# Placing the batch jobs of TensorE: two at a time behind the value matmuls

### What does this kernel compute?

```python
x = x + attn_a(layernorm(x))      # Wq, Wk, Wv, Wo with biases, causal, ALiBi
x = x + ffn(layernorm(x))         # 8 experts, top 2, gelu, for the first 1024 token rows
x = x + attn_b(layernorm(x))      # W_KQV, W_O, causal, RoPE
x = x + ffn(layernorm(x))

def attn(x):
    q, k, v = heads(x @ Wq.T), heads(x @ Wk.T), heads(x @ Wv.T)
    s = q @ k.T / 4 + bias_or_causal_mask
    return (softmax(s) @ v) @ Wo.T
def ffn(xf):
    h = gelu(ragged_dot(xf[tok], w1)); ys = ragged_dot(h, w2)
    return zeros.at[tok].add(ys * flat_w[order][:, None]) + bias
```

### What does the change do?

Jobs get their rounds from `batch_jobs`. Jobs of TensorE go in pairs to rounds with `t % 4 == 2`, so to every second group, except rounds 34 and 6 of a pair, where the `c` jobs are. Within a group, TensorE does its jobs behind the value matmuls instead of between the two heads' scores of the second round, ScalarE behind the group's last exponential and the copies of the accumulator, and the ring's order follows. The loads, norms, RoPE steps and stores are placed relative to the new rounds.

```diff
-def front(f):
-    for c in range(NQ):
-        at = 60 * c
-        out += [(max(0, at - 40), ("ld", f, c, 0)), (at + 1, ("cs", f, c, 0))]
-        out += [(at + 3 + i, ("ln", f, c, i)) for i in range(NEWTON + 3)]
-        out += [(at + 10 + 2 * i, ("xt", f, c, i)) for i in range(CH)]
-        for u in range(4):
-            t = at + 18 + 6 * u
-            out += [(t, ("qk", f, c, 2 * u)), (t + 2, ("qk", f, c, 2 * u + 1)),
-                    (t + 4, ("sw", f, c, u)), (t + 5, ("sp", f, c, u)), (t + 11, ("st", f, c, u))]
-        out += [(at + 42 + 2 * i, ("v", f, c, i)) for i in range(CH)]
...
+NO_JOB = (C_HI, C_LO)
+def slots_from(t, n):
+    found = []
+    while len(found) < n:
+        if t % 4 == 2 and t % STEPS not in NO_JOB:
+            found += [t, t]
+        t += 1
+    return found[:n]
+def batch_jobs(beta):
+    f = beta + 1 if beta + 1 < NB else None
+    r = beta - 1 if beta > 0 else None
+    out, loaded, xt_from = [], 0, 14
+    if r is not None:
+        out += [(8, ("rl", r, 0, 0)), (24, ("rc", r, 0, 0)), (25, ("rs", r, 0, 0))]
+    for c in range(NQ + 1):
+        norm = f is not None and c < NQ
+        proj = r is not None and c > 0
+        at = slots_from(xt_from, 20 if norm and proj else 16)
+        y_pos = (6, 8, 11, 13) if norm else (6, 8, 10, 12)
+        y_at = [at[k] for k in y_pos if proj]
+        if norm:
+            rest = [t for k, t in enumerate(at) if not (proj and k in y_pos)]
+            xt, turn = rest[:CH], rest[CH:]
+            out += [(loaded, ("ld", f, c, 0)), (xt[CH - 1], ("cs", f, c, 0))]
+            out += [(loaded + 7 + i, ("ln", f, c, i)) for i in range(NEWTON + 3)]
+            out += [(xt[i], ("xt", f, c, i)) for i in range(CH)]
+            for u in range(4):
+                q0, q1, v = turn[3 * u:3 * u + 3]
+                out += [(q0, ("qk", f, c, 2 * u)), (q1, ("qk", f, c, 2 * u + 1)), (v, ("v", f, c, u)),
+                        (q1 + 2, ("sw", f, c, u)), (q1 + 3, ("sp", f, c, u)), (q1 + 10, ("st", f, c, u))]
+            loaded = xt[CH - 1] + 2
+        if proj:
+            done = y_at[CH - 1] + 3
+            out += [(y_at[0] - 24, ("bl", r, c - 1, 0)), (y_at[0] - 14, ("bm", r, c - 1, 0))]
+            for i in range(CH):
+                out += [(y_at[i], ("y", r, c - 1, i)), (y_at[i] + 2, ("ba", r, c - 1, i))]
+            if routed(r, c - 1):
+                out += [(done, ("fn", r, c - 1, 0))]
+            out += [(done + 1, ("bs", r, c - 1, 0))]
+        xt_from = at[-1] + 1 if norm else at[0] + 60
...
 def ring_uses():
         for n in range(0, STEPS, 2):
-            seq += [("s", g, n, 0), ("s", g, n, 1), ("s", g, n + 1, 0)]
+            seq += [("s", g, n, 0), ("s", g, n, 1), ("s", g, n + 1, 0), ("s", g, n + 1, 1)]
             seq += [j for j in JOBS[g][n] if j[0] in RING_JOBS]
-            seq.append(("s", g, n + 1, 1))
...
 # ScalarE
                     exp_block(g, n + 1, 0)
-                    for j in JOBS[g][n]:
-                        job(*j)
                     exp_block(g, n + 1, 1)
                     if n + 1 == LATE_EVAC and g % (NG // 2):
                         acc_evac(g - 1, 0)
                     for qt, at in EVAC_STEP.items():
                         if n + 1 == at:
                             acc_evac(g, qt)
+                    for j in JOBS[g][n]:
+                        job(*j)
...
 # TensorE
                     score(g, n + 1, (0,))
-                    for j in JOBS[g][n]:
-                        job(*j)
                     if g + 1 < NG:
                         unit(g + 1, n + 1)
                     score(g, n + 1, (1,))
                     if n:
                         times_v(g, n // 2 - 1)
                     elif g % (NG // 2):
                         times_v(g - 1, GROUPS - 1)
+                    for j in JOBS[g][n]:
+                        job(*j)
```

More of the change, by code:

```diff
@@ L69 @@
 C_HI, C_LO = 34, 6
-def front(f):
-    out = []
-    for c in range(NQ):
-        at = 60 * c
-        out += [(max(0, at - 40), ("ld", f, c, 0)), (at + 1, ("cs", f, c, 0))]
-        out += [(at + 3 + i, ("ln", f, c, i)) for i in range(NEWTON + 3)]
-        out += [(at + 10 + 2 * i, ("xt", f, c, i)) for i in range(CH)]
-        for u in range(4):
-            t = at + 18 + 6 * u
-            out += [(t, ("qk", f, c, 2 * u)), (t + 2, ("qk", f, c, 2 * u + 1)),
-                    (t + 4, ("sw", f, c, u)), (t + 5, ("sp", f, c, u)), (t + 11, ("st", f, c, u))]
-        out += [(at + 42 + 2 * i, ("v", f, c, i)) for i in range(CH)]
-    return out
@@ L117, in jobs_of @@
     beta, p = divmod(g, PAIRS)
-    timed = (front(beta + 1) if beta + 1 < NB else []) + (back(beta - 1) if beta else [])
-    for t, job in sorted(timed, key=lambda x: x[0]):
-        if t // STEPS == p:
+    for t, job in sorted(batch_jobs(beta), key=lambda x: x[0]):
+        if min(t // STEPS, PAIRS - 1) == p:
             steps[t % STEPS].append(job)
@@ L135 @@
 JOBS = [jobs_of(g) for g in range(NG)]
-BEFORE = in_order(front(0))
-AFTER = in_order(back(NB - 1))
+BEFORE = in_order(batch_jobs(-1))
+AFTER = in_order(batch_jobs(NB))
 AFTER_AT = {i: [] for i in range(2, ETILES)}
```

### What did one profiled run look like?

One profiled execution on the slowest core, in us unless ns is written; L12 is line 12 of the kernel. 1 busy time (PEld: TensorE's weight loads), 2 busy tenths in 40 slices (PEclk: granted clock), 3 DMA queues, 4 the chain that ended last, 5 costly groups with the idle time before them and its releaser, 6 DMA issues.

```text
span 4979.1 us, 106866 instructions
## 1 busy us (share of the span) xinstructions
PE 4528.5 (91%) x41345; PEld 2590.5 (52%) x41345; DVE 2987.3 (60%) x3987; ACT 2877.8 (58%) x6419; POOL 813.5 (16%) x832
## 2 busy tenths in 40 slices
PE   4899999999999988999989999999999999899876
PEld 3454555555555544556855555555555555454565
DVE  3776676667666766663045667666776677675000
ACT  2466666667666655564235657666666667567211
POOL 3000001110111033220022320232122220100012
PEclk8899999999999998999978989999999999899798
DMA  6122223222332233234533322333233232220443
GB/s 164 42 57 51 50 65 78 71 68 45 79 77 67 57 87 92 70 75 129 188 108 79 92 67 52 80 99 93 45 89 86 77 74 53 63 56 22 138 158 126
DMA packets 238771, 406.97 MB, mean 82 GB/s; under 512 B 29324, under 2 KB 153484, under 8 KB 225164
## 3 DMA queue, kind: packets, MB, share of 16 engines
q1 hardware_dynamic: 235192, 391.76, 30.8%
q0 software_dynamic: 3072, 8.39, 0.5%
HBM read 264.25 MB, written 121.50 MB: 77 GB/s over the span
## 4 chain that ended last, share of the span: by engine, by line
PE 75%; ACT 8%; DVE 8%; issue 5%; DMA 3%; SPq 1%; POOL 1%; another core or an unknown queue 0%; ACTq 0%; DVEq 0%; POOLq 0%
PE ps_acc L810 23%; PE ps_r L761 19%; PE ps_p L784 10%; ACT probs L655 8%; PE ps_r L847 5%; DVE part_max L1009 4%; PE ps_r L894 4%; PE ps_p L883 4%; PE ps_r L851 3%; PE ps_r L855 2%; PE ps_r L767 2%; PE ps_p L790 1%; PE ps_r L841 1%; DMA hid_f<-rows_by_expert 1%; DVE stats L955 1%
## 5 line engine op out<-in xcount | busy, mean ns | idle before, releaser
L1009 DVE TENSOR_REDUCE part_max<-ps_p 128x2 f32<-128x1024 f32 (+3 forms) x2560 | 2658.2, 1063 | 1304.2 <-PE ps_p L784 841.6
L655 ACT ACTIVATE probs<-ps_r 128x512 f32<-128x512 f32 (+3 forms) x5120 | 2403.1, 535 | 1286.8 <-PE ps_r L761 647.0
L761 PE MATMUL ps_r<-q_stack,k_stack 54*128 54x512 f32 (+3 forms) x5120 | 1652.5, 444 | 36.0 <-ACT probs L655 13.3
L810 PE MATMUL ps_acc<-probs,v_head 128*17 128x256 f32 x18432 | 1344.0, 381 | 0.0
L784 PE MATMUL ps_p<-k_stack,q_stack 52*128 52x512 f32 (+3 forms) x5120 | 1146.6, 428 | 108.2 <-DVE part_max L1009 83.3
L761 PEld LDWEIGHTS ps_r<-q_stack,k_stack 54*128 54x128 f32 x5120 | 735.9, 190 | 686.1 <-ACT probs L655 491.3
L784 PEld LDWEIGHTS ps_p<-k_stack,q_stack 52*128 52x128 f32 x5120 | 573.9, 192 | 381.3 <-DVE part_max L1009 253.0
L810 PEld LDWEIGHTS ps_acc<-probs,v_head 128*17 128x17 f32 x18432 | 469.1, 98 | 515.2 <-ACT probs L655 100.1
L767 PE MATMUL ps_r<-id,mk 64*128 64x64 bf16 x4096 | 365.7, 199 | 0.0
L847 PE MATMUL ps_r<-xT,wqkv 128*128 128x256 f32 x1024 | 294.3, 416 | 46.6 <-ACT probs L655 40.0
L790 PE MATMUL ps_p<-id,mk 64*128 64x64 bf16 x4096 | 306.7, 200 | 0.0
(11 more groups left out here) (90 smaller groups left out, 2141.7 us busy)
## 6 DMA issues: line engine op xcount, KB each, us to landing
probs<-w_dram SPq DMA_DIRECT2D x60, 1024.0 KB, 8.2
q_stack<-parts SPq DMA_DIRECT2D x384, 128.0 KB
k_stack<-parts SPq DMA_DIRECT2D x384, 128.0 KB
parts<-pa SPq DMA_DIRECT2D x128, 256.0 KB, 2.5
parts<-pb SPq DMA_DIRECT2D x128, 256.0 KB, 3.3
o_sums<-acc_sb SPq DMA_DIRECT2D x1024, 17.0 KB
bk<-o_sums SPq DMA_DIRECT2D x64, 256.0 KB
bk<-recips SPq DMA_DIRECT2D x64, 256.0 KB
```

Source lines behind the costliest of these rows:

```text
L655: act.activation(probs[:, at % PBUF, u, 0:QW - q0], block_bank(g, n, u)[:, q0:QW], ACT.Exp)\
L761: mm[u] = pe.matmul(block_bank(g, n, u)[:, q0:QW], ks[s][r, kb * P:(kb + 1) * P], qs[s][r, qt * QW + q0:(qt + 1) * QW], start=True, stop=True)
L810: mm = pe.matmul(ps_acc[tile:tile + DH + 1, first:e % 2 * D + D], v_head[:, beta % 2, kb, 2 * p + u, :], probs[:, at % PBUF, u, lo - q0:to ...
L1009: dve.tensor_reduce(part_max[:, :, qb, kc], ps_p[:, p1_banks(g, n), 0:w], AX_X, ALU.max)\
```

### How fast was the old version?

| | |
|---|---|
| median of 3 runs | 5016.95 us (5013.16 to 5027.32) |
| profiled execution | 4980.91 us, span 4979.1 us |
| TensorE busy (PE) | 4528.5 us, 91% |
| VectorE busy (DVE) | 2987.3 us, 60% |
| ScalarE busy (ACT) | 2877.8 us, 58% |
| GpSimd busy (POOL) | 813.5 us, 16% |
| mean granted TensorE clock | 0.951 |

### What was predicted before the run?

TensorE, busy for 91% of the span, was taken to bound the kernel. From 5017 us, 115 us of jobs' waits were taken off and 10 us of delayed reductions added: 4912 us, range 4865 to 4980.

### Did it help?

The edit saved 5.7% of the run time.

The changed kernel takes 4730.57 us (median of 4 runs, 4722.12 to 4738.59) beside 5015.06 us of the kernel before (4 runs, 5001.03 to 5027.32): ratio 0.9433, 95% interval 0.9403 to 0.9464. The profiled execution of the changed kernel took 4727.35 us. Of seven later runs of the kernel before, two (5028.39 and 5040.11 us) were in a slower state and are left out where times are compared.

What follows compares the result with a forecast made beforehand.

Steps and rivals of the forecast that it cites:

- The waits for a score to be read: TensorE's jobs waiting for ScalarE to read a group's first score: 147.5 us in 480 waits, some four fifths (115 us) to go.
- 10 us would come back on the units: Reductions delayed by layernorm steps on VectorE, already holding TensorE for 83.3 us, would grow by an eighth, 10 us.
- the matmuls stay the same; the change moves the jobs: On TensorE, busy for 91% of the span, the matmuls were taken as unchanged, with only the jobs moved.
- The way to the other side: Pairs of jobs (2.3 us) starve VectorE and ScalarE; waits on reductions outgrow the gain, some 5050 us; slower: chance 0.06.

### Why was the prediction wrong?

**The direction was right, the size was not.** The forecast was 4912 us, 103 us faster; the kernel came to 4730.57 us, 284 us faster (ratio 0.9433, 0.9403 to 0.9464).

**The main cause.** TensorE works through groups of two rounds: it computes scores, which ScalarE reads from a ring of three banks, and units, the next pair's scores, which VectorE reads from other banks. A job of TensorE stood in the middle of its group, ahead of the second unit and the last score. Moved behind the group's value matmuls, a projection job (`qk`, `v` or `y`, four matmuls) costs its own length, 1.06 us, in place of 1.29 to 1.51 us. With this move alone, the jobs' rounds left as they were, the kernel took 4775.78 us beside 4996.4 us of the kernel before, 221 us less. Two traces of these kernels at nearly the same granted clock (0.950 and 0.951) are 203.6 us apart.

**The waits for a score to be read: right in sum.** It was said that the jobs' waits for a bank, 147.5 us, would go by four fifths (about 115 us) and that 10 us would come back on the units. All 147.5 us went, and 33.7 us came back: 23.3 us in waits of units for VectorE and 10.4 us in waits of scores for ScalarE. One of the 480 waits, 13.3 us where the second layer's attention starts, was of another kind: with the jobs moved, a wait of 13.6 us stood ahead of a score there. Both terms were too small, and it is luck that they nearly cancel. TensorE's idle time fell by 118.5 us over the two traces, near the 105 us of the sum.

**The step that failed: "the matmuls stay the same; the change moves the jobs".** The sum took only idle time and put the change of TensorE's busy time at nothing. It fell by 135.3 us, with the same 41345 matmuls. The traces of the five kernels split as follows (us):

| kernel | span | TensorE idle | TensorE busy | granted clock |
|---|---|---|---|---|
| before | 4979.1 | 450.6 | 4528.5 | 0.951 |
| before, with the unit put ahead of the job | 4878.3 | 351.0 | 4527.3 | 0.947 |
| before, with the job behind the value matmuls | 4775.5 | 316.5 | 4459.0 | 0.950 |
| before, with the jobs in pairs | 4826.5 | 396.1 | 4430.4 | 0.959 |
| changed | 4725.3 | 332.1 | 4393.2 | 0.958 |

- *The window is idle time, and the sum had it.* In full groups (no block of scores is masked, as in rounds 20 to 23) the next bank of the ring comes free 1.24 us after the group's start. Without a job in between, the second unit runs in that window. With the unit put ahead of the job and nothing else changed, the job still starts at 1.24 us, yet a full group with one job fell from 3.95 to 3.72 us and the kernel to 4883.03 us. In the traces this swap took 99.6 us from the idle time and 1.2 us from the busy time (the clock was lower by 0.004, so at an equal clock the busy time would have fallen by some 16 us more).
- *The halves of the array: busy time that the sum left out.* In masked groups (blocks on the causal edge, down to 128 queries, as in rounds 38 and 39) a score runs beside a matmul of the unit in the other half of the rows. Split by a job they run one after the other: such a group with a `qk` job took 3.76 us without any idle time, 3.71 us with the unit ahead of the job, and 3.38 us with the job behind the value matmuls. The move of the jobs alone took 69.5 us from the busy time, at nearly the same clock; how much of it is due to such groups stays open. The two heads' scores start 3 ns apart, and two take 0.50 us as one does. The Trainium skill, "TensorE: Matmul & The Clock Gate", Part 3, states that matmuls at different tile positions run concurrently in the same array, and the trace agrees.
- *The way in and out of a job, shared by a pair: also left out.* In a pair the second matmul starts 320 ns after the first, the following ones 216 ns apart, and the next score 309 ns after the last. Two jobs in a row take 1.92 us where two apart take 2.12, so a pair saves 0.2 us. The changed kernel has 204 groups with two projection jobs, where 24 had them before; 180 times 0.2 us give an estimate of 36 us. The Trainium skill, "TensorEngine Tiling (Array Packing)", Key Properties, says that a change of the tiling mode drains the engine. The trace fits that but does not prove it as the cause: a first step of 291 ns also stands where, after idle time, an expert matmul follows a `y` job of the same shape (seven times in the kernel before).
- *The clock.* A part of the 135.3 us is not the order of the work but less time at the lower clock (below).

**The chain was a hint, not a price.** On the chain that ended last ScalarE had 8% of the span before, some 400 us, nearly three times the 147.5 us in the profile's list of waits, and after the change 3%, some 140 us. So more hung on ScalarE than the list said. But the fall of that share does not measure the gain. Given to a tenth, the exponential's share went from 7.6% to 2.2% of the span with the move of the jobs alone, which is 273 us less for 203.6 us of span, and to 6.3% with the pairs alone, which is 74 us less for 152.6 us of span.

**The way to the other side did not come.** It was feared that two jobs in a row would starve the other engines, which then could not catch up. Groups without a job take 2.66 us (rounds 22 and 23) and 2.32 us (38 and 39) in either kernel. Only in a few rounds are they longer, such as rounds 2 and 3 with 2.86 us for 2.66. The price is the 23.3 us in waits of units for VectorE.

**The clock.** Five runs of the kernel before lie between 5009.4 us at a mean granted clock of 0.942 and 4937.3 us at 0.960, about 4 us for each 0.001. The changed kernel ran at 0.954 to 0.959 and took 4722.1 us at 0.959, so at an equal clock the change is worth about 215 us; of the measured 284 us about 70 would then go with the clock. Of the 253.8 us between the two traces (0.951 and 0.958) it would be about 28 us. At an equal clock most of the gain is the place: some 200 us with the move alone. The pairs alone are worth 102 us (4937.3 and 4835.5 us, both at 0.960), but on top of the move only about 25 us (4764.1 and 4738.6 us, both at 0.954), probably because both save the same displaced units. Both kernels with pairs ran high (0.954 to 0.965), the unpaired ones at 0.942 to 0.960, 0.949 to 0.954 and 0.942 to 0.949. That pairs keep the clock up is only argued from these; no run isolates it.

### What carries over to other kernels?

When one engine interleaves two streams, put other work at the end of a group, where both streams have been issued, and not between their halves: it is then priced at its own length. To size such a move, take the difference in start-to-start length between groups with and without the job (1.29 and 1.44 us here, for 1.06 of work). The idle time in the list of waits gives only a part: it priced the full group rightly (0.27 us, for 0.23 gained) and the masked group at nothing (for 0.38 gained). Put matmuls of another shape next to each other where the order allows it (0.2 us for each pair here).

### What did the runs show of the hardware?

The idle time of TensorE's matmul side is a lower bound of a wait, since the modelled end of a matmul covers part of it. The idle time of the weight loads is an upper bound, since it also counts time in which matmuls run. Ahead of one `v` job of the kernel before (at 859.03 us of its trace) they are 0.27 and 0.71 us.

Five runs of one kernel spread by 1.5% (4937.3 to 5009.4 us) in line with the mean granted clock (0.960 to 0.942). It is worth noting the clock of each run before a small difference is believed.
